# Cross-attention and a mixture of experts on one core: down-products three units behind, another order of units, weights split during attention

**Profile.** How to read it: one execution, slowest core, us unless ns; L and a number is a source line. 1 busy time by engine, 2 the same in 40 slices (tenths; PEclk the granted TensorE clock), 3 DMA queues, 4 the chain that set the end, 5 groups by cost and what they waited for, 6 DMA issues and landing times.

```text
span 234.5 us, 4150 instructions
## 1 busy us (share of the span) xinstructions
PE 210.8 (90%) x1326; PEld 171.8 (73%) x1326; DVE 130.2 (56%) x510; ACT 147.6 (63%) x437; POOL 110.9 (47%) x116
## 2 busy tenths in 40 slices
PE   6899779999999999999998966687999999999992
PEld 5787559998889989899887955464676777677761
DVE  3369944464736556478656233694635555555553
ACT  3256487978879685886979851355646464545452
POOL 6049313164735455233455414425357875555560
PEclk9999999999999999999999995879999999999998
DMA  5950294000000000000008400000363333331002
GB/s 158 263 153 4 29 380 166 0 0 4 0 3 3 0 3 1 3 0 0 4 7 233 128 0 0 0 0 0 128 238 116 109 114 114 113 111 45 0 3 89
DMA packets 11765, 15.94 MB, mean 68 GB/s; under 512 B 1088, under 2 KB 6720, under 8 KB 11744
## 3 DMA queue, kind: packets, MB, share of 16 engines
q1 hardware_dynamic: 11600, 15.55, 21.6%
q10 hardware_dynamic: 144, 0.13, 0.2%
HBM read 15.09 MB, written 0.59 MB: 67 GB/s over the span
## 4 chain that ended last, share of the span: by engine, by line
PE 51%; ACT 13%; issue 12%; DVE 10%; POOL 9%; DMA 2%; POOLq 1%; SPq 0%; DVEq 0%; ACTq 0%
PE bank L825 9%; PE bank L901 9%; PE bank L827 8%; PE bank L826 8%; POOL ctx L365 7%; PE bank L881 6%; PE bank L891 5%; ACT probs L409 4%; DVE bank L718 3%; PE bank L991 2%; DMA w_raw<-wk 2%; ACT probs_t L427 2%; DVE b_l L722 2%; ACT x_sb L440 2%; ACT u L402 2%
## 5 line engine op out<-in xcount | busy, mean ns | idle before, releaser
L318 POOL TENSOR_TENSOR probs<-probs,row_inv 128x512 f32<-128x512 f32 x32 | 33.3, 1040 | 58.1 <-DVE row_inv L607 58.1
L365 POOL TENSOR_TENSOR ctx<-x_sb,gates_all 128x512 f32<-128x512 f32 x32 | 41.1, 1284 | 39.0 <-ACT x_sb L440 39.0
L409 ACT ACTIVATE probs<-probs,row_min 128x128 f32<-128x128 f32 x128 | 49.6, 397 | 0.8 <-DVE row_min L598 0.8
L440 ACT ACTIVATE x_sb<-bank 128x512 f32<-128x512 f32 x34 | 20.3, 598 | 35.4 <-PE bank L827 35.4
L718 DVE TENSOR_TENSOR bank<-bank,ctx 128x512 f32<-128x512 f32 x32 | 22.4, 699 | 32.0 <-POOL ctx L365 31.9
L598 DVE CUSTOM_DVE_ANT_0 probs<-bank,bias 128x128 f32<-128x128 f32 x128 | 29.5, 287 | 11.5 <-PE bank L881 10.9
L901 PE MATMUL bank<-u,probs_t 128*128 128x128 f32 x256 | 34.6, 278 | 0.0
L901 PEld LDWEIGHTS bank<-u,probs_t 128*128 128x128 f32 x256 | 31.2, 192 | 1.1
L427 ACT ACTIVATE probs_t<-bank 128x512 f32<-128x512 f32 x32 | 19.0, 593 | 11.8 <-PE bank L891 11.7
L409 ACT ACTIVATION_READ_ACCUMULATOR probs<-probs,row_min 128x1 f32 x128 | 25.1, 196 | 0.0
L446 ACT ACTIVATE b_h<-bank 128x512 fp32r<-128x512 f32 x34 | 20.2, 593 | 7.7 <-DVE bank L718 6.6
(11 more groups left out here) (128 smaller groups left out, 435.1 us busy)
## 6 DMA issues: line engine op xcount, KB each, us to landing
gates_all<-gates_scratch SPq DMA_DIRECT2D x32, 256.0 KB, 3.3
w_raw<-experts SPq DMA_DIRECT2D x1, 3264.0 KB, 11.6
w_raw<-wq SPq DMA_DIRECT2D x2, 256.0 KB, 4.4
w_raw<-wk SPq DMA_DIRECT2D x2, 256.0 KB, 5.7
w_raw<-wv_t SPq DMA_DIRECT2D x1, 512.0 KB, 6.2
w_raw<-wo SPq DMA_DIRECT2D x2, 256.0 KB, 6.3
out_t<-normed_t SPq DMA_DIRECT2D x2, 256.0 KB, 2.0
x_sb<-x SPq DMA_DIRECT2D x1, 384.0 KB, 6.8
```

The source lines that it names most:

```text
L318: nc.gpsimd.tensor_tensor(at, at, over(row_inv[:, s % 2], T), ALU.mult).then_inc(probs_ready, 1)
L365: nc.gpsimd.tensor_tensor(gated[:, k % 2, :], silu[:, k % 2, :], gates_all[:, g % RING, :], ALU.mult).then_inc(gated_done, 1)
L409: last = nc.scalar.activation(at, at, ACT.Exp, scale=-1.0, bias=row_min[:, s % 2, h:h + 1], accum_out=row_sum[:, s % 2, h:h + 1])
```

**Old kernel.**

| what | value |
| --- | --- |
| time, median of 3 | 238.49 us |
| the profiled execution's own time, its span | 236.28 us, 234.5 us |
| TensorE busy, VectorE, ScalarE, GpSimd | 90%, 56%, 63%, 47% |
| granted TensorE clock 130 to 140, 140 to 150, 150 to 160, 160 to 170 us | 1.00, 0.66, 0.83, 1.00 |
| L440 silu, L365 gate, L718 acts, mean | 598, 1284, 699 ns |
| L446 high part, L722 low part, mean | 593, 681 ns |
| L318 GpSimd normalising, L328 weight's low part, L324 weight's high part in attention, mean | 1040, 1034, 503 ns |

**Computes.**

```python
x = x + xattn(layernorm(x), ctx)      # x, ctx: (8, 128, 128); 16 heads of 64, causal
x = x + ffn(layernorm(x))
def ffn(x):                           # H = I = 128, E = 16, TOP_K = 4, 1024 tokens
    router_logits = x @ gate_w.T
    _, sel = top_k(router_logits + expert_bias, 4)
    rw = softmax(router_logits[sel])
    g = zeros((T, E)).at[arange(T)[:, None], sel].add(rw)
    for e in range(E):
        routed += g[:, e:e+1] * (silu(x @ w1[e].T) * (x @ w3[e].T) @ w2[e].T)
    return silu(x @ sw1.T) * (x @ sw3.T) @ sw2.T + routed
```

**Change tried.** The products run three units behind instead of two, over four buffers of activations instead of two. Twelve first-half units come before the first of the second half, instead of eight and the shared one's second half; the latter is now the last unit. GpSimd splits the weights of experts 0 to 15 during attention, instead of 0 to 7, and that of expert 16 in units 3 and 5; ScalarE splits none in the units. VectorE makes the low part of unit k - 1 before the product of unit k, and the second half's router is spread over units 5 to 11. TensorE takes the router's transposed gates after unit 12.

```diff
-    OWN, EARLY = 12, 8
-    UNIT_ORDER = [(e, 0) for e in range(EARLY)] + [(0, 1)]
-    for e in range(EARLY, E + 1):
-        UNIT_ORDER += [(e, 0), (e - EARLY + 1, 1)]
-    UNIT_ORDER += [(e, 1) for e in range(E - EARLY + 2, E + 1)]
+    OWN = 12
+    FIRST = 12
+    UNIT_ORDER = [(e, 0) for e in range(FIRST)]
+    for e in range(FIRST, E + 1):
+        UNIT_ORDER += [(e, 0), (e - FIRST + 1, 1)]
+    UNIT_ORDER += [(e, 1) for e in range(E - FIRST + 2, E + 1)] + [(0, 1)]
...
-    EARLY_W_STEPS = [*range(4, 17), 24, 25, 26]
+    ACTS = 4
+    LAG = 3
+    WEIGHT_STEPS = {}
+    for i in range(2 * OWN):
+        WEIGHT_STEPS.setdefault(5 + i // 2 if i < OWN else 11 + i - OWN, []).append(i)
+    for i in range(2 * OWN, 2 * E):
+        WEIGHT_STEPS.setdefault(23 + i - 2 * OWN, []).append(i)
...
+        def acts_bank(k):
+            return acts_ps[0] if k == 0 else acts_ps[(k + 1) % 2]
...
@ sync
-            for g in range(EARLY):
+            for g in range(FIRST):
                 load_gates(g)
             store_gates(1)
-            for g in range(EARLY, len(GATED_UNITS)):
+            for g in range(FIRST, len(GATED_UNITS)):
                 load_gates(g)
@ gpsimd
-                if s in (4, 7):
+                if s in (4, 7) and t < ALL_STEPS - 1:
                     rstd_of(2 * (t // STEPS) + (s == 7))
-                if t in EARLY_W_STEPS:
-                    i = EARLY_W_STEPS.index(t)
+                for i in WEIGHT_STEPS.get(t, []):
                     (high part of weight i // 2 if i is even, low part if odd)
...
+            gate_silu(1)
+            rstd_of(B - 1)
             for k, (e, n) in enumerate(UNIT_ORDER):
-                if e > 0:
+                if e > 0 and k > 1:
                     gate_silu(k)
-                if k % 2 == 1 and EARLY + k // 2 <= E:
-                    w_low_part(EARLY + k // 2)
+                if k == 3:
+                    w_high_part(E)
+                if k == 5:
+                    w_low_part(E)
@ scalar
             def acts_high_part(k):
                 act.wait_ge(acts_made, k + 1)
-                if k >= 2:
-                    act.wait_ge(y_added, k - 1)
-                nc.scalar.activation(acts_h[:, 0, k % 2, :], acts_ps[k % 2][:], ACT.Copy).then_inc(acts_high, 1)
+                if k >= ACTS:
+                    act.wait_ge(y_added, k - ACTS + 1)
+                nc.scalar.activation(acts_h[:, k % ACTS // 2, k % 2, :], acts_bank(k)[:], ACT.Copy).then_inc(acts_high, 1)
...
             def step(t):
+                if t == ALL_STEPS - 3:
+                    silu_of(0)              (it stood behind the step's other work)
...
-            w_high_of(EARLY) ... take_ln2(2) ... route_exps(1) ... take_gates(1)
-            for k in range(5, WORK_UNITS - 2):
-                if k % 2 == 1 and EARLY + k // 2 + 1 <= E:
-                    w_high_of(EARLY + k // 2 + 1)
-                acts_high_part(k)
-                silu_of(k + 2)
+            for k in range(2, WORK_UNITS):
+                if k == 5:
+                    take_ln2(2)
+                if k == 11:
+                    route_exps(1)
+                silu_of(k)
+                acts_high_part(k - 1)
+                if k == 13:
+                    take_gates(1)
+                if k == UNIT_OF[E, 0] + LAG + 1:
+                    out_part(0)
@ vector
-            norm_batch(B - 1, 1)
-            make_acts(1)
-            acts_low_part(0)
-            split_ln2(2)
-            route_logits(1)
-            route_pick(1)
-            make_acts(2)
-            acts_low_part(1)
-            route_rank(1)
-            ...
-            for k in range(5, WORK_UNITS):
-                make_acts(k)
-                acts_low_part(k - 1)
+            acts_low_part(0)
+            make_acts(1)
+            norm_batch(B - 1, 1)
+            for k in range(2, WORK_UNITS):
+                acts_low_part(k - 1)
+                make_acts(k)
+                if k == 5:
+                    split_ln2(2)
+                if k == 7:
+                    route_logits(1)
+                if k == 8:
+                    route_pick(1)
+                if k == 9:
+                    route_rank(1)
+                if k == 10:
+                    route_shift(1)
+                if k == 11:
+                    route_weights(1)
             acts_low_part(WORK_UNITS - 1)
@ tensor
-            down(0)
-            up_h1(2)
-            up_h3(2)
-            up_h1(3)
-            pe.wait_ge(probs_t_ready, ALL_STEPS)
-            turn_ln2(2)
-            up_h3(3)
-            pe.wait_ge(ln2_raw, 3)
-            make_logits(4, 8)
-            for k in range(4, WORK_UNITS):
-                if k == EARLY:
-                    pe.wait_ge(ln2_low, 3)
+            for k in range(2, WORK_UNITS):
                 up_h1(k)
                 up_h3(k)
-                if k < 7:
-                    down(k - 3)
-                if k >= 6:
-                    down(k - 2)
+                if k >= LAG:
+                    down(k - LAG)
+                if k == 4:
+                    pe.wait_ge(probs_t_ready, ALL_STEPS)
+                    turn_ln2(2)
                 if k == 6:
+                    pe.wait_ge(ln2_raw, 3)
+                    make_logits(4, 8)
+                if k == 12:
                     pe.wait_ge(logits_taken, 2)
                     turn_gates(1)
-                if k == EARLY:
+                    pe.wait_ge(ln2_low, 3)
+                if k == 14:
                     pe.wait_ge(gates_t_ready, 2)
                     open_y(4, 8)
-            for k in range(WORK_UNITS - 2, WORK_UNITS):
+            for k in range(WORK_UNITS - LAG, WORK_UNITS):
                 down(k)
```

More of the change, by code:

```diff
@@ L71, in xattn_moe_program @@
     GATED_BEFORE = [sum(e > 0 for e, n in UNIT_ORDER[:k]) for k in range(WORK_UNITS + 1)]
-    EARLY_W_STEPS = [*range(4, 17), 24, 25, 26]
+    ACTS = 4
[5 more added lines that the diff above has]
+        WEIGHT_STEPS.setdefault(23 + i - 2 * OWN, []).append(i)
     ROUTER_STEP = 19
-    assert len(EARLY_W_STEPS) == 2 * EARLY
     assert STEPS == 8 and UNITS == GROUPS and HALVES == 2 and E % 2 == 0
@@ L215, in xattn_moe_program @@
         w_high_made, w_low_made = sem("w_high_made"), sem("w_low_made")
-        early_high_made = sem("early_high_made")
         out_copied, out_stored = [sem(f"out_copied{n}") for n in range(HALVES)], sem("out_stored")
+        def acts_bank(k):
+            return acts_ps[0] if k == 0 else acts_ps[(k + 1) % 2]
         def f32(ap):
@@ L318, in normalise, with w_high_part, w_low_part @@
                 nc.gpsimd.tensor_tensor(at, at, over(row_inv[:, s % 2], T), ALU.mult).then_inc(probs_ready, 1)
-            def early_high_part(e):
+            def w_high_part(e):
                 if e == 0:
                     pool.wait_ge(w_loaded, 16)
-                nc.gpsimd.tensor_copy(w_h(e), w_raw[:, e]).then_inc(early_high_made, 1)
-            def early_low_part(e):
-                pool.wait_ge(early_high_made, e + 1)
+                if e == OWN:
+                    pool.wait_ge(q_made, PAIRS * UNITS)
+                    pool.wait_ge(k_made, PAIRS * UNITS)
+                nc.gpsimd.tensor_copy(w_h(e), w_raw[:, e]).then_inc(w_high_made, 1)
+            def w_low_part(e):
+                pool.wait_ge(w_high_made, e + 1)
                 nc.gpsimd.tensor_tensor(w_l(e), w_raw[:, e], f32(w_h(e)), ALU.subtract).then_inc(w_low_made, 1)
@@ L338, in step @@
                     normalise(t + 2, s + 2)
-                if s in (4, 7):
+                if s in (4, 7) and t < ALL_STEPS - 1:
                     rstd_of(2 * (t // STEPS) + (s == 7))
-                if t in EARLY_W_STEPS:
-                    i = EARLY_W_STEPS.index(t)
+                for i in WEIGHT_STEPS.get(t, []):
                     if i % 2 == 0:
-                        early_high_part(i // 2)
+                        w_high_part(i // 2)
                     else:
-                        early_low_part(i // 2)
+                        w_low_part(i // 2)
                 if t == ROUTER_STEP - 1:
@@ L363, in gate_silu @@
                 pool.wait_ge(gate_loaded[g % RING], 16 * (g // RING + 1))
-                pool.wait_ge(acts_made, k - 1)
+                if k >= 2:
+                    pool.wait_ge(acts_made, k - 1)
                 nc.gpsimd.tensor_tensor(gated[:, k % 2, :], silu[:, k % 2, :], gates_all[:, g % RING, :], ALU.mult).then_inc(gated_done, 1)
-            def w_low_part(e):
-                pool.wait_ge(w_high_made, e - EARLY + 1)
-                nc.gpsimd.tensor_tensor(w_l(e), w_raw[:, e], f32(w_h(e)), ALU.subtract).then_inc(w_low_made, 1)
+            gate_silu(1)
+            rstd_of(B - 1)
             for k, (e, n) in enumerate(UNIT_ORDER):
-                if e > 0:
+                if e > 0 and k > 1:
                     gate_silu(k)
-                if k % 2 == 1 and EARLY + k // 2 <= E:
-                    w_low_part(EARLY + k // 2)
+                if k == 3:
```

(40 more changed lines are left out.)

**Forecast.** The prediction took TensorE to set the time after attention. Its terms, -6 - 10 + 8.5 + 0.5 - 0.5 = -7.5 us, gave 231.0 us, range 227.0 to 235.5.

**Outcome.** Faster: a run takes 4.7% less time than it did.

The kernel after takes 227.06 us (median of 4 runs, 225.46 to 228.06), against 238.4 us for the kernel before (median of 4, 237.27 to 238.69). The ratio is 0.9526, with a 95% interval of 0.9458 to 0.9595: 4.7% faster, 11.3 us by the medians. The forecast of 231.0 us had the direction; the time lies at the lower edge of its range of 227.0 to 235.5. The profiled execution took 226.43 us, its span is 224.6 us, 9.9 us shorter than before.

A forecast was written before the change was run, and what follows sets the result against it.

The forecast's parts named there:

- Step 1: Units after attention: with down-products three units behind, the activations' low part is ready earlier, so TensorE stops waiting for it.
- Step 2: Steady units after attention: TensorE's pace falls from 2.32 to 2.09 us a unit, -6 us over some 26 units.
- Step 3: VectorE in the units: product, high part, low part, next product form a loop of about 2.0 us, just inside 2.09.
- Step 4: Exit of attention and router's pieces: the 3.89 us wait goes, the 3.03 us one shrinks; with slow matmuls some 10 us return.
- Step 5: Late second-half router after unit 12: stops near 4 and of 3 to 4 us, low clock after each, 8 to 9 us back.
- Step 6: GpSimd in attention: the added weight parts, 12 us, fit into its waits and cost at most 1 us.
- the tail: End of the run: the tail, now without a gating, gives 0.5 us.

**Why the prediction was right in direction and too small in size.**

**The main cause.** The kernel went from 238.4 to 227.06 us, and the greater part of these 11.3 us comes from one thing: the down-product no longer waits for the low part of the activations. In the kernel before VectorE made the product of unit k first, which waits for GpSimd's gating, and only behind it the low part of unit k - 1; TensorE, two units behind, waited for a low part 15 times, 8.3 us in all. The longest of these waits, 3.9 us, stood at the exit of attention; the other 14 sum to 4.4 us, and each also delayed the matmuls behind it. With VectorE's two lines swapped, and nothing else, the kernel before took 230.89 us, a ratio of 0.9728 (0.9647 to 0.9810). Of the waits for a low part only the one at the exit was left, and TensorE's stretch from the end of attention to the start of its last matmul fell from 92.5 to 84.5 us; the whole change brought it to 82.8 us. Conversely, with the old order of the two lines and a distance of two put back, the changed kernel took 235.58 us and the stretch 91.7 us. The rest of the change, a better exit of attention, a later router and another order of units, nearly cancels out: with the two remedies put back that stretch of 91.7 us is close to the 92.5 us of the kernel before. The steps below show the parts; what the new order of units is worth by itself no run shows.

**Step 1, three units behind makes the low part early enough.** The effect was right, and the distance is able to bring it about, but it is not needed. With the distance set back to two the changed kernel kept its stretch (83.0 us), since VectorE's new order, the low part ahead of the next product, does the same; with the order of the lines set back it kept it too (83.3 us), by the distance. Either uncouples the down-product; the forecast took the new order only for a risk, a tight loop.

**Step 2, -6 us in the steady part.** The pace went from 2.32 to 2.10 us a unit as forecast. Between the down-products with the low part at 168.94 and 228.05 us of the kernel before lie 25 units and eight small matmuls of 0.81 us together; (59.11 - 0.81) - 25 x 2.10 = 5.8 us. But two waits ahead of it, for a high part at 161.38 us and a low part at 163.21 us, cost 1.9 us more: these starts come 0.90 and 1.50 us behind the matmul before them, where the pace is 0.23. The rows of the kernel before:

```profile
161.38 0.49 PE L988 MATMUL bank<-b_h,w_own_h 128*128 128x512 f32 x1 [0.51 <-ACT b_h L446]
...
163.21 0.50 PE L991 MATMUL bank<-b_l,w_own_h 128*128 128x512 f32 x1 [1.11 <-DVE b_l L722]
```

Both were gone with VectorE's two lines swapped and nothing else. The forecast left them out. This is the term that was mis-sized: the down-product's waits behind the exit were worth near 8 us, not 6. The swap alone shows 8.1 us in the profiles' stretches and 6.9 us in the medians.

**Step 3, VectorE's loop of about 2.0 us stays inside 2.09.** It does. Right behind attention, where nothing else holds it up, the loop ran at 1.97 us in the kernel after (products at 142.00, 143.97 and 145.93 us). In the steady part VectorE's products start 2.10 us apart, with 0.67 us in each unit in which it waits for the high part:

```profile
200.29 0.70 DVE L721 TENSOR_TENSOR bank<-bank,ctx 128x512 f32<-128x512 f32 x1
...
201.65 0.69 DVE L725 TENSOR_TENSOR b_l<-bank,b_h 128x512 fp32r<-128x512 f32 x1 [0.67 <-ACT b_h L463]
...
202.39 0.70 DVE L721 TENSOR_TENSOR bank<-bank,ctx 128x512 f32<-128x512 f32 x1
```

TensorE's matmuls of 512 columns start 0.23 us apart at the full granted clock and 0.43 us apart behind a stop, where the granted clock is 1.2 GHz. The Trainium skill, "TensorE: Matmul & The Clock Gate", section "Wait — 56ns, not 53.3ns?", gives 426.7 ns at 1.2 GHz and 215.7 ns at 2.4 GHz for 512 columns; the first agrees with the trace, the second is lower than the 0.23 us seen here, and the trace decides.

**Step 4, the exit and the router's old wait give back 10 us.** Right. In the kernel before, TensorE waited 3.89 us for the first low part and 3.03 us behind the router's pieces. In gaps between starts, beyond the pace, the two were 4.06 and 3.20 us, the slow matmuls behind them 3.3 us, together 10.6 us. The gain at the exit is a real one: with the old exit of attention put back the changed kernel took 231.15 us and its stretch grew by 4.2 us.

**Step 5, the late router takes 8 to 9 us back.** Right in both places and a little low. The stop for the gates' transposes was 4.26 us (forecast near 4), that for the first second-half gates 2.51 us (forecast 3 to 4). In gaps between starts, beyond the pace, 4.42 + 2.68 us; slow matmuls 2.9 us and a rest of 0.6 us at the exit make 10.6 us. So steps 4 and 5 cancel in the profiles, where the forecast had 1.5 us left over. That the router's pieces lengthen VectorE's loop by about 3 us was near: six successive products took 12.5 us from the first start to the last (147.90 to 160.40 us), 2.0 us more than at 2.10 each. The chain behind the first stop reads as forecast, ScalarE in the kernel after:

```profile
162.01 0.26 ACT L439 ACTIVATE route<-route 128x64 f32<-128x64 f32 x1 [1.11 <-DVE route L697]
162.29 1.28 ACT L457 ACT_TABLE_LOAD   x1
163.58 0.60 ACT L457 ACTIVATE x_sb<-bank 128x512 f32<-128x512 f32 x1
```

ScalarE waits for VectorE's shift, takes the exponential, loads silu's table again, and only then makes the silu of unit 11, whose h1 stood ready since about 159.0 us (its last matmul starts at 158.56 us and lasts 0.40). The Trainium skill, "ScalarE: Activation LUTs", section "What ACT_TABLE_LOAD costs", gives about 1283 ns for the load, and the trace agrees with 1.28 us. From there the gating, the product and the router's weights follow, on which TensorE's transposes wait.

The second stop came out shorter than forecast: the 7.5 us from the copy of the gates to the first gating with them, read from the kernel before, were not the gates' own way: that gating waited for its silu. In the kernel after the copy starts at 169.98 us and the gating does wait for the gates, until 175.39 us, 5.4 us later:

```profile
175.39 2.49 POOL L382 TENSOR_TENSOR ctx<-x_sb,gates_all 128x512 f32<-128x512 f32 x2 [8.64 <-DMA gates_all<-gates_scratch]
```

With the second half's router back at units 2 to 6 the changed kernel took 221.41 us: both stops were gone and the stretch was 5.9 us shorter still. That part of the change cost time.

**Step 6, the added splits fit into attention.** They do: from VectorE's first softmax reciprocal to the end of attention's last product 117.6 us passed before and 117.8 us after, and that product ended at 138.40 and 138.23 us. What the forecast did not see is what they are worth under the new order of units. With the splits of experts 8 to 16 back in the units the changed kernel took 241.72 us, slower than the kernel before, since TensorE waited 17.9 us for weights whose low part stood behind a waiting gating, from expert 12 on one unit ahead of its use. Whether splits placed earlier in the units would do as well as those in attention was not tried. In the kernel before, where the order of units asks for them later, moving the splits brought 1.1% (235.31 us).

**The sum.** Forecast -7.5 us; in the profiles -9.7 in the stretch. Of that 5.8 are the steady pace, 1.9 the earlier waits, 0.5 the tail, the last wait of the run for a low or a high part (beyond the pace 1.29 us before and 0.76 us after), 0.0 steps 4 and 5; about 1.5 us lies in small gaps that were not assigned. The other 1.6 us up to the 11.3 of the medians is within what separates single executions (225.46 to 228.06 after, 237.27 to 238.69 before). That the time of 227.06 us lies inside the forecast's range, which begins at 227.0, is luck by that same spread.

**What to carry to other kernels.**

In an engine's in-order list, put the work that is ready ahead of the work that must wait: a result that stands behind another unit's wait arrives with that wait, and its reader on another engine pays for it. Where two remedies (a longer distance, another order) do the same, the second may be a swap of two lines without more buffers. When part of a change moves a chain later, price the point where its result is asked for: here the late router cost 5.9 us, more than the 4.2 us that the better exit had won. Before the length of a transfer is read from a row, look at what the row waited for.

**What the runs showed of the hardware.**

A stop of TensorE of 2.3 to 2.5 us could be enough for slow matmuls behind it. In the kernel after they start 0.43 us apart right from 177.50 us, after 2.51 us of waiting. With the second half's router moved back to units 2 to 6 they do so from 151.56 us, just behind a wait of 2.27 us that ended at 150.97. The lower pace need not come at once: in the kernel before, after the wait of 3.03 us, matmuls ran at the full pace from 153.20 us and at 0.43 us only from 154.81. Three stops of 1.6 us, with the weights of experts 8 to 16 split in the units, and one of 1.85 us, with the old exit of attention put back, had none behind them. A stop of the longer kind thus costs more than its length: in the kernel after 15 slow matmuls behind two stops were 2.9 us.
